# One-core graph attention layer: warm TensorE, other order of the first groups, other banks and another queue at the ends

**Trace summary.** One profiled execution on the slowest core, in us unless ns is written; L12 is line 12 of the kernel. 1 busy time (PEld: TensorE's weight loads), 2 busy tenths in 40 slices (PEclk: granted clock), 3 DMA queues, 4 the chain that ended last, 5 costly groups with the idle time before them and its releaser, 6 DMA issues.

```text
span 1496.0 us, 25761 instructions
## 1 busy us (share of the span) xinstructions
PE 1476.8 (99%) x6603; PEld 1223.5 (82%) x6603; DVE 1414.0 (95%) x1950; ACT 1364.6 (91%) x1899; POOL 1309.0 (88%) x568
## 2 busy tenths in 40 slices
PE   7999999999999999999999999999999999999998
PEld 5878888888888888888888888888888888888887
DVE  7879999999999999999999999999999999999996
ACT  7979989899989998899988998899988999889985
POOL 2569988899988999899998999889998999989995
PEclk9999999999999999999999999999999999999999
DMA  9367666565855577555765558555775557655682
GB/s 322 125 253 257 237 246 249 201 206 198 211 197 196 198 209 211 189 199 207 199 205 203 200 198 214 190 196 198 208 210 195 200 206 198 208 186 198 200 218 88
DMA packets 119581, 307.83 MB, mean 206 GB/s; under 512 B 34144, under 2 KB 52832, under 8 KB 119408
## 3 DMA queue, kind: packets, MB, share of 16 engines
q1 hardware_dynamic: 90384, 299.91, 57.7%
q0 software_dynamic: 29152, 7.37, 5.8%
HBM read 290.46 MB, written 25.20 MB: 211 GB/s over the span
## 4 chain that ended last, share of the span: by engine, by line
PE 97%; DVE 1%; DMA 1%; ACT 0%; POOL 0%; issue 0%; DVEq 0%
PE psum L1107 31%; PE psum L1101 31%; PE psum L1103 31%; PE psum L1035 3%; PE psum L1025 1%; DMA x_sb<-x 1%; DVE stats L652 0%; PE psum L1057 0%; POOL p_lo L418 0%; ACT psum L539 0%; PE psum L1081 0%; PE psum L1165 0%; DVE ring L788 0%; DVE ring L926 0%; DVE ring L707 0%
## 5 line engine op out<-in xcount | busy, mean ns | idle before, releaser
L418 POOL TENSOR_TENSOR p_lo<-ring,p_hi 128x1024 fp32r<-128x1024 f32 x512 | 1246.9, 2489 | 123.9 <-ACT p_hi L561 114.2
L1101 PE MATMUL psum<-p_hi,node_hi 128*128 128x512 f32 x2048 | 797.8, 390 | 2.9 <-DVE ring L747 2.3
L1103 PE MATMUL psum<-p_hi,node_lo 128*128 128x512 f32 x2048 | 796.8, 389 | 0.0
L539 ACT ACTIVATE psum<-r_buf,neg_f,f 128x512 f32<-128x512 f32 x1022 | 757.7, 774 | 38.0 <-DVE ring L802 37.4
L802 DVE SCALAR_TENSOR_TENSOR ring<-psum,f,ring 128x512 f32<-128x512 f32 x1022 | 720.5, 748 | 47.8 <-ACT psum L539 34.6
L819 DVE TENSOR_TENSOR psum<-psum,ring 128x1024 f32<-128x1024 f32 x504 | 617.7, 1226 | 0.1
L561 ACT ACTIVATE p_hi<-ring 128x1024 fp32r<-128x1024 f32 x511 | 542.3, 1061 | 62.0 <-PE psum L1107 60.3
L1107 PE MATMUL psum<-p_lo,node_hi 128*128 128x512 f32 x2048 | 552.1, 389 | 0.3 <-POOL p_lo L418 0.3
L1101 PEld LDWEIGHTS psum<-p_hi,node_hi 128*128 128x128 f32 x2048 | 384.5, 188 | 83.8 <-DVE ring L747 2.7
L1107 PEld LDWEIGHTS psum<-p_lo,node_hi 128*128 128x128 f32 x2048 | 384.3, 188 | 80.9 <-POOL p_lo L418 1.1
L1103 PEld LDWEIGHTS psum<-p_hi,node_lo 128*128 128x128 f32 x2048 | 384.5, 188 | 79.2
(11 more groups left out here) (93 smaller groups left out, 209.9 us busy)
## 6 DMA issues: line engine op xcount, KB each, us to landing
ring<-adj_t SPq DMA_DIRECT2D x256, 1024.0 KB, 4.7
x_sb<-x SPq DMA_DIRECT2D x16, 512.0 KB, 5.7
out<-ring SPq DMA_DIRECT2D x16, 512.0 KB, 3.0
out<-acc POOLq DMA_DIRECT2D x28, 256.0 KB, 4.5
r_buf<-r_rows SPq DMA_DIRECT2D x7, 512.0 KB, 5.4
ring<-x_plus_hw SPq DMA_DIRECT2D x1, 1024.0 KB, 5.2
out<-ring SPq DMA_DIRECT2D x4, 256.0 KB, 2.3
r_buf<-a SPq DMA_DIRECT2D x1, 256.0 KB, 4.0
```

The lines of the kernel that those rows point to most:

```text
L418: nc.gpsimd.tensor_tensor(p_lo[:, k % LS, :], ring_f[:, k, :], p_hi[:, k % HS, :].bitcast(F32), ALU.subtract).then_inc(p_lo_ready, 1)
L539: nc.scalar.activation(psum[:, W0 + half, :], r_buf[:, row, half * 512:(half + 1) * 512], ACT.Relu, bias=neg_f1[:, bass.ts(jt, 1)], scale= ...
L1101: nc.tensor.matmul(psum[:, bank, :], node_hi[:, jt, features(bank)], p_hi[:, jt % HS, columns(bank)], start=(jt == 0), stop=False)
L1103: nc.tensor.matmul(psum[:, bank, :], node_lo[:, jt, features(bank)], p_hi[:, jt % HS, columns(bank)], start=False, stop=False)
```

**Timings so far.**

| | us |
|---|---|
| median of 3 runs | 1499.2 (1498.51 to 1499.31) |
| the profiled execution: its time | 1497.74 |
| its span | 1496.0 |
| TensorE (PE) busy | 1476.8 (99%) |
| VectorE (DVE) busy | 1414.0 (95%) |
| ScalarE (ACT) busy | 1364.6 (91%) |
| GpSimd (POOL) busy | 1309.0 (88%) |

**Task.**

```python
h0 = maximum(layernorm(x), 0.0)                  # "node"
h = h0 @ W
s1 = h @ a[:256, 0]; s2 = h @ a[256:, 0]
e = leaky_relu(s1[:, None] + s2[None, :], 0.01)
e = where(adj > 0, e, -9e15)
out = x + h + softmax(e, axis=1) @ h0
```

**Change tried.**

- TensorE turns the identity 30 times into bank 3 before the first nodes are ready.
- The load of the second group of x is issued before the wait for the first.
- The first groups are written out on ScalarE, VectorE and TensorE. For group 0 both halves are turned before its products.
- In each later group ScalarE makes the high part of group g (not g+1) before the nodes of g+1, and the square root of group g+2 (not g+3). VectorE makes the scales of g+2 around the taking of s and h and among the statistics of g+3 (before: scales of g+3 among the statistics of g+4).
- h of the last group goes to banks 1 and 3 (before 2 and 3), the turned maximum to bank 2; both halves are taken after the second masked tile. The first step's low products follow the high ones bank by bank.
- The last store is issued by ScalarE's queue instead of SyncE's.

```diff
 TINY = 1e-30
+WARM_UP = 30
 WEIGHT_SCALE = 2.0 ** -21
...
                     .then_inc(weights_loaded, 16)
+            load_x(1, 1)
             sp.wait_ge(x_loaded[0], 16)
-            for s in range(1, XS):
+            for s in range(2, XS):
                 load_x(s, s)
...
                 store_tail(part * TB // 2 + 2)
-                sp.wait_ge(scaled_too, part * 3 + 3)
-                sp.wait_ge(tail_added, part + 1)
-                store_tail(part * TB // 2)
+                if part == 0:
+                    sp.wait_ge(scaled_too, 3)
+                    sp.wait_ge(tail_added, 1)
+                    store_tail(0)
...
                 if ahead >= 1:
+                    high_node(g, s)
                     nodes(g + 1, (s + 1) % XS, free)
                 copy_turned(g, 1, ahead == 0)
-                if ahead >= 3:
-                    root(g + 3, s + 3)
-                if ahead >= 1:
+                if ahead >= 2:
+                    root(g + 2, s + 2)
+                if ahead == 1:
                     high_node(g + 1, (s + 1) % XS)
...
             copy_turned(0, 0)
+            copy_turned(0, 1)
             root(1, 1)
-            copy_turned(0, 1)
+            high_node(0, 0)
             nodes(1, 1, False)
-            high_node(0, 0)
+            copy_turned(1, 0)
             root(2, 2)
+            copy_turned(1, 1)
+            nodes(2, 2, False)
+            copy_turned(2, 0)
             root(3, 3)
             high_node(1, 1)
-            for s in range(1, XS):
-                group(s, s, free=(s + 1 >= XS))
+            copy_turned(2, 1)
+            nodes(3, 3, False)
+            copy_turned(3, 0)
+            root(4, 4)
+            high_node(2, 2)
+            copy_turned(3, 1)
+            nodes(4, 0)
+            root(5, 5)
+            high_node(3, 3)
             with act.Fori(1, NI - 1) as i:
...
+            act.wait_ge(scaled_too, 6)
+            act.wait_ge(tail_added, 2)
+            act.dma_start(out_t[:, NB * TB - 4:NB * TB - 2, :], out_tail[:, TB // 2:TB // 2 + 2, :])\
+                .then_inc(tail_stored, 16)
...
-            def take_h(g, s, pair, stored=None):
...
-                if stored is not None:
-                    dve.wait_ge(xh_stored[s], stored)
+            def take_s(g, pair):
...
+            def take_xh(g, s, pair, stored=None):
...
+                if stored is not None:
+                    dve.wait_ge(xh_stored[s], stored)
+                banks = slice(4 + 2 * pair, 6 + 2 * pair)
                 nc.vector.tensor_tensor(xh[s][:, 2 * pair:2 * pair + 2, :], psum[:, banks, 0:F],
...
+            def take_h(g, s, pair, stored=None):
+                take_s(g, pair)
+                take_xh(g, s, pair, stored)
...
             scales(1, 1)
-            statistics_and_variance(2, 2)
-            statistics_and_variance(3, 3)
-            scales(2, 2)
...
-            def group(g, s, stored=None, loaded=None, ahead=4):
...
-                take_h(g, s, 0, stored)
-                if ahead >= 4:
-                    dve.wait_ge(x_loaded[s], loaded)
...
+            def group(g, s, stored=None, loaded=None, ahead=3):
...
+                two = (s + 2) % XS
+                if ahead >= 2:
+                    scale_step(g + 2, two, 0)
+                take_s(g, 0)
+                if ahead >= 2:
+                    scale_step(g + 2, two, 1)
+                take_xh(g, s, 0, stored)
+                if ahead >= 2:
+                    scale_step(g + 2, two, 2)
+                if ahead >= 3:
+                    dve.wait_ge(x_loaded[(s + 3) % XS], loaded)
                     for k in range(G):
-                        last = statistics(g + 4, k)
+                        last = statistics(g + 3, k)
                         if k == G - 1:
                             last.then_inc(stats_done, 1)
-                        scale_step(g + 3, (s + 3) % XS, k)
-                    scale_step(g + 3, (s + 3) % XS, G)
-                    variance(g + 4, s)
-                elif ahead == 3:
-                    scales(g + 3, (s + 3) % XS)
+                        if k < 2:
+                            scale_step(g + 2, two, 3 + k)
+                    variance(g + 3, (s + 3) % XS)
+                elif ahead == 2:
+                    scale_step(g + 2, two, 3)
+                    scale_step(g + 2, two, 4)
                 take_h(g, s, 1)
...
                 nc.vector.tensor_tensor(xh[XS - 1][:, PG * pair:PG * (pair + 1), :],
-                                        psum[:, 2 + pair, :].rearrange("p (k f) -> p k f", f=F),
+                                        psum[:, 1 + 2 * pair, :].rearrange("p (k f) -> p k f", f=F),
                                         x_sb[:, T - G + PG * pair:T - G + PG * (pair + 1), :],
...
-            for s in range(XS):
+            take_h(0, 0, 0)
+            statistics_and_variance(2, 2)
+            scales(2, 2)
+            take_h(0, 0, 1)
+            statistics_and_variance(3, 3)
+            scale_step(3, 3, 0)
+            take_h(1, 1, 0)
+            scale_step(3, 3, 1)
+            scale_step(3, 3, 2)
+            take_h(1, 1, 1)
+            scale_step(3, 3, 3)
+            scale_step(3, 3, 4)
+            dve.wait_ge(x_loaded[0], 32)
+            for k in range(G):
+                last = statistics(XS, k)
+            last.then_inc(stats_done, 1)
+            variance(XS, 0)
+            for s in range(2, XS):
                 group(s, s, loaded=32)
...
                 for s in range(XS):
-                    group(i * XS + s, s, 16 * i, 16 * (i + 2))
+                    group(i * XS + s, s, 16 * i, 16 * (i + 1 + (s > 0)))
             for s in range(XS - 1):
-                group((NI - 1) * XS + s, s, 16 * (NI - 1), ahead=XS - 1 - s)
+                group((NI - 1) * XS + s, s, 16 * (NI - 1), 16 * NI, ahead=XS - 1 - s)
             dve.wait_ge(last_s_ready, 1)
...
             dve.wait_ge(s2_max_turned, 1)
-            nc.vector.tensor_reduce(s2_max[:, 1:2], psum[:, 1, 0:P], AX_X, ALU.max).then_inc(c_ready, 1)
+            nc.vector.tensor_reduce(s2_max[:, 1:2], psum[:, 2, 0:P], AX_X, ALU.max).then_inc(c_ready, 1)
             dve.wait_ge(c_ready, 1)
...
             nc.vector.tensor_scalar(f1[:, :], f1[:, :], WEIGHT_SCALE, None, ALU.mult).then_inc(factors_ready, 1)
-            take_last_h(0)
             dve.wait_ge(factors_ready, 3)
...
                     if first and k == 1:
+                        take_last_h(0)
                         take_last_h(1)
...
             pe.wait_ge(ident_ready, 2)
+            for n in range(WARM_UP):
+                nc.tensor.transpose(psum[:, 3, 0:P], ident[:, :], ident[:, :])
...
-            turn_pair(0, 0, 0)
-            pe.wait_ge(wx_ready, KF * 2)
-            with pe.Fori(0, NI - 1) as i:
-                for s in range(XS):
-                    turn_pair(i * XS + s, s, 1)
-                    product(i * XS + s, 0)
-                    turn_pair(i * XS + s + 1, (s + 1) % XS, 0)
-                    product(i * XS + s, 1)
-            for s in range(XS - 1):
-                g = (NI - 1) * XS + s
+            def group(g, s):
                 turn_pair(g, s, 1)
                 product(g, 0)
-                turn_pair(g + 1, s + 1, 0)
+                turn_pair(g + 1, (s + 1) % XS, 0)
                 product(g, 1)
...
+            turn_pair(0, 0, 0)
+            turn_pair(0, 0, 1)
+            pe.wait_ge(wx_ready, KF * 2)
+            product(0, 0)
+            product(0, 1)
+            turn_pair(1, 1, 0)
+            for s in range(1, XS):
+                group(s, s)
+            with pe.Fori(1, NI - 1) as i:
+                for s in range(XS):
+                    group(i * XS + s, s)
+            for s in range(XS - 1):
+                group((NI - 1) * XS + s, s)
             turn_pair(NG - 1, XS - 1, 1)
...
             def last_h(k, kf):
-                mm = last_part(k, slice(0, F), psum[:, 2 + k // PG, k % PG * F:(k % PG + 1) * F], kf)
+                mm = last_part(k, slice(0, F), psum[:, 1 + 2 * (k // PG), k % PG * F:(k % PG + 1) * F], kf)
                 if k % PG == PG - 1 and kf == KF - 1:
...
             pe.wait_ge(s2_max_ready, 1)
-            nc.tensor.matmul(psum[:, 1, 0:P], s2_max[:, 0:1].to_broadcast([P, P]), ident[:, :], start=True, stop=True)\
+            nc.tensor.matmul(psum[:, 2, 0:P], s2_max[:, 0:1].to_broadcast([P, P]), ident[:, :], start=True, stop=True)\
                 .then_inc(s2_max_turned, 1)
...
                     pe.wait_ge(half_hi_ready, 1)
-                    pe.wait_ge(h_used, 2 + (NG - 1) * PG + 1)
                     for bank in (0, 2):
                         high_products(bank, jt)
+                    pe.wait_ge(p_lo_ready, 1)
+                    for bank in (0, 2):
+                        low_product(bank, jt)
                     pe.wait_ge(p_hi_ready, 1)
-                    high_products(1, jt)
-                    pe.wait_ge(h_used, 2 + NG * PG)
-                    high_products(3, jt)
```

(5 more changed lines are left out.)

**Effect.** The edit hardly moved the run time (+0.2%).

| | us | ratio to before, 95% interval |
|---|---|---|
| before, median of 14 runs | 1499.06 | |
| after, median of 14 runs | 1501.69 (1501.4 to 1503.32) | 1.002 (1.0013 to 1.0027) |
| span of the profiled execution: before / after | 1496.0 / 1500.4 | |

The change makes the kernel 2.6 us slower. The runs of before beside the experiments fall into two groups, up to 1499.02 us at a mean granted clock of 0.999 or 1.000 and from 1499.15 us on at 0.997 or 0.998, and its profiled execution (1497.74 us, 1.3 us under its median) is one of the quickest. So the two traces lie 4.4 us apart; read differences of the traces with that in mind.

The account below looks back on a forecast made before the run. The root loop, about 4.55 us a group against TensorE's 4.37, was to pace the first stage, ending 0.3 us earlier to 1 us later; with 0.5 (large step) and at most 0.2 (store), about 0.7 off 1499.2: 1498.5 us, range 1495.6 to 1500.4.

Parts of the forecast that it names:

- The loop itself: First stage, square root to nodes to next root: about 4.55 us a group against TensorE's 4.37.
- The lead left at group 4: First stage: second group's products about 3 us ahead; ScalarE, late at group 4, leaves some 0.8 us of it.
- The sum: Whole kernel: stage 0.3 us earlier to 1 us later, plus smaller gains; about 0.7 us off 1499.2.
- The first products: First eight product passes on TensorE: turning the identity while x loads brings them to full speed, 1.8 us.
- The first large step: Large stage's start: VectorE without the 0.69 us taking, first masked tile 1.1 us earlier; 0.5 us gained after later takings.
- The last store by ScalarE: Kernel's end: only the store's issue moves to ScalarE, worth 0.2 us at most.
- The strongest way out: First stage: root loop below 4.37 us, early lead of 3.3 us survives, 1495.2 us; faster by over 0.2% given 0.18.

**Why the prediction was wrong.**

The prediction was 1498.5 us, 0.7 us under the 1499.2 us of before, with a range of 1495.6 to 1500.4; measured are 1501.69 us, 2.6 us over before (1499.06 in the same runs) and outside the range.

**The main cause.** In the new order of the first stage the square root of group g+2 stands at the end of ScalarE's group g, behind the second copy, and VectorE makes the scales behind it, with a taking and two statistics among the steps. That closes a loop: root, scales, nodes, copy, next root. It takes 4.86 us a group where TensorE needs 4.37, and it paces the stage for nine groups, so the stage ends 4.7 us later in the traces. With only the root moved ahead of the copy, and all other engines' programs unchanged, the pitch falls to 4.50 us and the kernel from 1501.69 to 1499.01 us, the time of before. With only the last two scale steps moved ahead of the statistics, which shortens the same loop, it falls to 4.59 us and 1499.75.

**The loop itself was foreseen, its size was not.** The prediction put it at 4.55 us: 2.1 us from root to nodes and 2.45 us from nodes to the next root. The second measured 2.46 us (42.72 to 45.18), the first 2.39 us (40.33 to 42.72). The step that failed is this first term. The prediction took 1.24 us for the bare scale steps and added 0.86 (a taking and two statistics, less 0.4 of hidden latency). The trace adds 1.15: 0.52 by the taking and 0.41 by the two statistics (0.93 together), and two terms that were left out, 0.10 by the copy of s that also stands among the steps and 0.13 because the nodes start 0.33 us after the last step's start and not 0.20. So the loop's excess over TensorE's pace was forecast at 0.18 us at most and measured at 0.49. Nine times 0.49 is 4.4 us, where 1 to 2 us were forecast for eleven groups. Of the 4.4 us the first turn alone gives 1.0, as it took 5.40 us, with a wait of VectorE for a store in it; the other eight had an excess of 0.43 each.

**The lead left at group 4.** The prediction let the changed kernel come into the loop 0.8 us ahead. The second product of group 1 led by 3.5 us (18.30 against 21.76), the first of group 2 by 2.2 (21.82 against 24.01), and the second of group 4 was 0.1 us late (35.06 against 34.93). So this term was 0.9 us too good. A part of it is a collision that the prediction didn't have: VectorE's first step of the variance, 0.17 us elsewhere, took 1.32 us at 18.64 and 0.97 us at 24.22, and each time ended within 0.02 us of GpSimd's low part. ScalarE waited 1.40 and 0.39 us for these variances ahead of its root. The traces of all five kernels tried with the new order show the pair; in those with the old order this step takes at most 0.33 us. No run moved the low part alone, so that GpSimd holds VectorE up there is read from the times that agree.

**The sum.** A lead of 0.8 us less 1.1 to 2.0 us (eleven groups at 0.1 to 0.18) makes the stage 0.3 to 1.2 us later, and the prediction wrote 0.3 us earlier to 1 us later. Its 0.7 us then counts the stage at nothing. By its own terms the kernel would have come out between 1498.8 and 1499.7 us, still under what was measured.

**The first products.** The forecast of 1.8 us at that spot holds: 16 passes took 3.73 us, where eight took 3.68 before. At the end of the stage it is worth 1.3 us in the new order (the stage ended at 86.83 without the turns and at 85.50 with them). In the old order it is less than nothing (81.10 without, 81.90 with, one trace each): the second trace shows TensorE at half speed later, with a granted clock of 0.67 between 20 and 25 us. Nor does the gain come in each execution. In the trace with the two scale steps moved, and in the one with the root moved as well, the clock was down to 0.73 and 0.66 between 10 and 15 us in spite of the turns, and the 16 passes took 4.47 and 4.93 us, where they took 4.89 without turns.

**The first large step.** Forecast 0.5 us, and the first masked tile did come 1.1 us earlier against the rest of the kernel, as forecast. What is left of it is 0.3 us in the changed kernel, whose matmuls there ran at half speed, and 0.4 to 0.5 us in kernels without that (with the root moved ahead of the copy the stage ended 1.58 us later than before and the last products 1.09).

**The last store by ScalarE.** Forecast at most 0.2 us. From VectorE's last instruction to the end of the span it is 2.98 us before and 2.91 after: nothing.

**The range.** The strongest way out was looked for on the quick side, at 1495.2 us. A loop sum of small steps between two engines had at least as much room on the slow side: 0.3 us more a group was enough.

What stays open: the rest of the change with the old order of the groups took 1499.94 us, ratio 1.0009 (0.9999 to 1.0018). Its span is 2.4 us longer than that of before: 0.7 us are there by VectorE's last instruction, and 1.7 us are a wait for TensorE's sequencer at the end. That wait was not tried alone. The earlier load and the other banks were not tried alone either.

**What to carry to other kernels.**

When work of two engines is reordered, follow one item round (here root, scales, nodes, copy, next root) and compare the sum with the pace of the engine that binds; busy shares don't show such a loop, as each engine in it idles. Put the instruction that starts the other engine's chain ahead of independent work on its own engine: here one copy, worth 0.48 us, in front of the root cost 2.7 us of the kernel. When shortening the loop, look for the next limit: with the root ahead of the copy and the scale steps ahead of the statistics VectorE's own program took 4.5 us a group, and the time (1499.71 us) was no better than with the root alone moved (1499.01).

**What the runs showed of the hardware.**

The place of code can matter a great deal. Without 30 matmul instructions ahead of its loops TensorE had gaps of up to 5.0 us in the large stage and the kernel took 1552.84 instead of 1501.69 us, with 67 packets in the instruction queue instead of 22. In the old order of the groups the same 30 instructions could go without a gap (21 packets, 1497.89 us). The Trainium skill's page "Runtime: NRT & Kernel Launch", section "Instruction fetch mechanics", says that a taken branch whose target lies outside the current window of two pages must wait for a DMA fetch of that page, and that instructions come in blocks of 16 KiB. The trace agrees as far as it shows them: 1.10 MB in 67 packets are 16.4 KB each, and the gaps lie in loops. So a kernel with some instructions fewer on an engine has to be compared by stages before its total is believed.

The granted clock fell at another spot from kernel to kernel, and the idle time ahead of it doesn't settle where. In the changed kernel it fell at 97.27 us after idle times of 1.65 and 0.35 us; with the root moved TensorE had the same waits at that spot (1.64 and 0.35 us) and stayed at full speed. With the old order and the turns it fell at about 20 us, in products that began after 1.98 us of idle time, while the kernel before stayed at full speed through 2.26 us ahead of 93.42. Each such stretch lasted 3 to 4 us and cost up to 1.7 us where it stood, of which the rest of the schedule hid a part.

The granted clock doesn't show every slow start: between 10 and 15 us it reads 1.00 in the kernel before, whose product passes took 0.46 us each there, and 1.00 in the changed kernel, whose passes took 0.23. The time of one pass shows it.
